# Probabilities of the first sequence transposed by DMA, on the queue that also loads

## What was changed

Sequence 0's T steps vanish from TensorE, ScalarE and VectorE; SyncE issues a DMA transpose for each row tile of sequence 0, as for the others. The first four loads of gate and up weights, which stood ahead of everything in SyncE's order, are issued after the transpose of tile 11. The waits on T follow. The list `FIRST` keeps its T words, which no engine answers to any more.

```diff
--- before.py
+++ after.py
@@ -102,14 +102,13 @@
 NU = len(UNITS[0])
 UNIT = [{x: n for n, x in enumerate(units)} for units in UNITS]
 
-TBANKS = [(i + 8) // 8 for i in range(NT)]
 BANK = {}
 NBANK = 0
 for _s in range(NSEQ):
     for _g, _kind, _n in STEPS[_s]:
-        if _s == 0 and _kind in ("T", "LT"):
+        if _kind == "LT":
             BANK[(_s, _kind, _n)] = NBANK
-            NBANK += TBANKS[_n] if _kind == "T" else 1
+            NBANK += 1
 
 
 def build_nc():
@@ -264,13 +263,9 @@
 
         def probs_transposed(e, s, n):
 
-
-            if s == 0:
-                banks_done(e, p_bank(s, n) + TBANKS[n])
-            else:
-                e.wait_ge(s_pt[0], 16 * ((s - 1) * 8 + n // 2 + 1))
-                if n:
-                    e.wait_ge(s_pt[1], 16 * ((s - 1) * 8 + (n + 1) // 2))
+            e.wait_ge(s_pt[0], 16 * (s * 8 + n // 2 + 1))
+            if n:
+                e.wait_ge(s_pt[1], 16 * (s * 8 + (n + 1) // 2))
 
         def banks_done(e, n):
 
@@ -332,8 +327,6 @@
         def ln_bank(n):
             return BANK[(n // NT, "LT", n % NT)]
 
-        def p_bank(s, i):
-            return BANK[(s, "T", i)]
 
 
         def prog_tensor(e):
@@ -404,16 +397,6 @@
                                              ident[:], mask[:], start=False, stop=False)
                             if ch >= jc - 2:
                                 mm.then_inc(s_sc, 1)
-                    elif kind == "T" and s == 0:
-                        e.wait_ge(s_p, s * NT + n + 1)
-                        for tb in range(TBANKS[n]):
-                            b = p_bank(s, n) + tb
-                            e.wait_ge((s_ta, s_tv)[b % 2], (b - 2) // 2 + 1)
-                            for jb in range(8 * tb, min(8 * tb + 8, n + 1)):
-                                mm = e.transpose(ps_t[b % 2][:, (jb % 8) * 128: (jb % 8) * 128 + 128],
-                                                 p_buf[:, (n % 2) * T + jb * 128: (n % 2) * T + jb * 128 + 128],
-                                                 ident[:])
-                            mm.then_inc(s_tr, 1)
                     elif kind == "LT":
                         ln_transpose(n)
                     elif kind in KINDS:
@@ -543,24 +526,11 @@
                         e.wait_ge(s_negm, i + 1)
                         if n >= 2:
 
-                            if s == 0:
-                                e.wait_ge(s_tr, p_bank(s, n - 2) + TBANKS[n - 2])
-                            else:
-                                e.wait_ge(s_pt[n % 2], 16 * ((s - 1) * 8 + n // 2))
+                            e.wait_ge(s_pt[n % 2], 16 * (s * 8 + n // 2))
                         L = (n + 1) * 128
                         e.activation(p_buf[:, (n % 2) * T: (n % 2) * T + L], ps_s[:, 0:L], AF.Exp,
                                      bias=negm[:, n % 2: n % 2 + 1], scale=SCALE,
                                      accum_out=rsum[:, n % 2: n % 2 + 1]).then_inc(s_exp, 1)
-                    elif kind == "T" and s == 0:
-                        for tb in range(TBANKS[n]):
-                            b = p_bank(s, n) + tb
-                            if b % 2 == 0:
-                                nb = min(8, n + 1 - 8 * tb)
-                                e.wait_ge(s_tr, b + 1)
-                                e.copy(kv[:, 16384:].rearrange("p (j c) -> p j c", j=NT)
-                                       [:, 8 * tb: 8 * tb + nb, (n % 4) * 128: (n % 4) * 128 + 128],
-                                       ps_t[0][:, 0: nb * 128].rearrange("p (j c) -> p j c", j=nb)
-                                       ).then_inc(s_ta, 1)
                     elif kind == "SD":
                         ln_std(n if n < 8 else n + 3, slice(n, n + 1 if n < 8 else n + 4))
                     elif kind == "CV":
@@ -678,16 +648,6 @@
                         e.wait_ge(s_nrm, i + 1)
                         e.tensor_scalar(p_buf[:, m * T: m * T + L], p_buf[:, m * T: m * T + L],
                                         rrec[:, m: m + 1], None, ALU.mult).then_inc(s_p, 1)
-                    elif kind == "T" and s == 0:
-                        for tb in range(TBANKS[n]):
-                            b = p_bank(s, n) + tb
-                            if b % 2:
-                                nb = min(8, n + 1 - 8 * tb)
-                                e.wait_ge(s_tr, b + 1)
-                                e.tensor_copy(kv[:, 16384:].rearrange("p (j c) -> p j c", j=NT)
-                                              [:, 8 * tb: 8 * tb + nb, (n % 4) * 128: (n % 4) * 128 + 128],
-                                              ps_t[1][:, 0: nb * 128].rearrange("p (j c) -> p j c", j=nb)
-                                              ).then_inc(s_tv, 1)
                     elif kind == "ST":
                         ln_stats(n)
                     elif kind == "SQ":
@@ -769,10 +729,7 @@
                     e.wait_ge(s_lnst, 32 * s)
 
                     e.wait_ge(s_exp, s * NT)
-                    if s == 1:
-                        e.wait_ge(s_tr, p_bank(0, NT - 1) + 2)
-                    else:
-                        probs_transposed(e, s - 1, NT - 1)
+                    probs_transposed(e, s - 1, NT - 1)
                     for k, buf in enumerate((scale_bc, bias_bc)):
                         e.dma_start(out=buf, in_=scr_ln[s, k].rearrange("p t -> (p t)").partition_broadcast(128)
                                     ).then_inc(s_bc[k], 16)
@@ -849,10 +806,11 @@
             load_first((4, 5, 6, 7))
             load_w(2)
             load_first(range(8, NT))
-            for n in range(4):
-                load_gu(n)
             for s in range(NSEQ):
-                for n in range(NT if s else 0):
+                for n in range(NT):
+                    if s == 0 and n == 12:
+                        for k in range(4):
+                            load_gu(k)
 
                     g = n // 4
                     if g and n % 4 == 0:
```

## What the kernel has to compute

```python
# x: (32, 2048, 1024) f32; w_qkv (1536, 1024), w_out (1024, 512), b_out (1024)
# w_gate, w_up: (3072, 1024) int32; w_down: (1024, 3072) int32
xn = layernorm(x)
q, k, v = split(xn @ w_qkv.T)                     # inner dimension 512
sim = where(causal, (q @ k.T) * 512**-0.5, -max)
a = softmax(sim) @ v @ w_out.T + b_out
h = silu(xn @ (w_gate / 127).T) * (xn @ (w_up / 127).T)
out = x + a + h @ (w_down / 127).T
```

## Where the time went without the edit

| what | value |
|---|---|
| runs | 2776.63, 2971.43, 3329.01 us |
| profiled execution | 2779.01 us, span 2777.5 us |
| cores | 2768.9 to 2777.5 us, clock 0.993 to 0.996 |
| TensorE busy, whole span | 2703.7 us (97%) |
| TensorE busy 50-100, 100-150, 150-200, 200-250 us | 42.36, 38.15, 49.40, 48.40 us |
| DMA share in the same stretches | 1.06, 0.99, 0.94, 0.94 |
| DMA share 250-300 us | 0.58 |

### Profiler output for the unedited kernel

The page is one execution under the profiler, slowest core; times in us unless marked ns, Lnnn a source line. Parts: engine busy times, 40 slices in busy tenths (PEclk is TensorE's granted clock), DMA queues, the critical chain, the costliest instruction groups (busy, mean ns, idle before and its releaser), DMA issues.

```text
span 2777.5 us, 33252 instructions; the slowest of 8 cores (2768.9 to 2777.5 us)
## 1 busy us (share of the span) xinstructions
PE 2703.7 (97%) x13096; PEld 1262.2 (45%) x13096; DVE 763.8 (27%) x1031; ACT 415.1 (15%) x526; POOL 65.1 (2%) x119
## 2 busy tenths in 40 slices
PE   6799999999999999999999999999999999999998
PEld 2355444444445444444444544444444454444443
DVE  3442311223243331122324333122333421101110
ACT  3431110110022110011012211011102211001100
POOL 3000000000000000000000000000000000000000
PEclk9999999999999999999999999999999999999999
DMA  9997633343313453343512254424350223142422
GB/s 248 114 121 147 202 124 139 113 141 125 122 20 53 147 191 124 115 138 102 174 68 35 65 182 156 143 96 146 101 192 19 40 68 125 58 151 87 126 74 86
DMA packets 159895, 324.94 MB, mean 117 GB/s; under 512 B 65696, under 2 KB 65792, under 8 KB 158464
## 3 DMA queue, kind: packets, MB, share of 16 engines
q1 hardware_dynamic: 139440, 240.96, 28.7%
q0 software_dynamic: 14256, 59.82, 9.9%
q10 hardware_dynamic: 6048, 22.02, 2.4%
HBM read 295.70 MB, written 52.48 MB: 125 GB/s over the span
## 4 chain that ended last, share of the span: by engine, by line
PE 94%; issue 2%; DVE 2%; ACT 1%; DMA 1%; another core or an unknown queue 0%; SPq 0%; DVEq 0%; ACTq 0%; POOL 0%; POOLq 0%
PE ps_s L371 32%; PE ps_s L495 18%; PE ps_u L371 16%; PE ps_u L495 6%; PE ps_s L398 4%; PE ps_u L446 4%; PE ps_u L459 4%; PE ps_u L450 3%; PE ps_u L454 3%; PE ps_s L487 3%; PE ps_u L487 1%; DMA kv<-w_qkv 0%; DVE mx L659 0%; DVE mx L661 0%
## 5 line engine op out<-in xcount | busy, mean ns | idle before, releaser
L495 PE MATMUL ps_s<-kv,wd_buf 128*128 128x512 bf16 x2304 | 505.1, 379 | 0.0
L371 PE MATMUL ps_s<-xn_fm,wu_buf 128*128 128x512 bf16 x2048 | 462.9, 379 | 0.0
L371 PE MATMUL ps_s<-xn_fm,wg_buf 128*128 128x512 bf16 x2048 | 462.9, 379 | 0.0
L495 PEld LDWEIGHTS ps_s<-kv,wd_buf 128*128 128x128 bf16 x2304 | 225.4, 98 | 271.9
L371 PEld LDWEIGHTS ps_s<-xn_fm,wu_buf 128*128 128x128 bf16 x2048 | 200.2, 98 | 240.7
L371 PEld LDWEIGHTS ps_s<-xn_fm,wg_buf 128*128 128x128 bf16 x2048 | 200.2, 98 | 240.7
L711 DVE SCALAR_TENSOR_TENSOR kv<-ps_s,sil_buf 128x1024 bf16<-128x1024 f32 x128 | 156.8, 1225 | 517.8 <-PE ps_s L371 517.3
L588 ACT ACTIVATE sil_buf<-ps_s 128x1024 bf16<-128x1024 f32 x128 | 130.9, 1023 | 1099.7 <-PE ps_s L371 1099.6
L371 PE MATMUL ps_u<-xn_fm,wg_buf 128*128 128x512 bf16 x1024 | 231.5, 379 | 0.0
L371 PE MATMUL ps_u<-xn_fm,wu_buf 128*128 128x512 bf16 x1024 | 231.5, 379 | 0.0
L734 DVE SCALAR_TENSOR_TENSOR res<-ps_s,bias,res 128x1024 f32<-128x1024 f32 x48 | 61.6, 1284 | 471.4 <-PE ps_s L495 471.4
(11 more groups left out here) (84 smaller groups left out, 1305.2 us busy)
## 6 DMA issues: line engine op xcount, KB each, us to landing
wg_buf<-scr_g SPq DMA_DIRECT2D x192, 256.0 KB, 3.0
wu_buf<-scr_u SPq DMA_DIRECT2D x192, 256.0 KB, 2.8
wd_buf<-scr_d SPq DMA_DIRECT2D x64, 768.0 KB, 4.4
res<-x_t SPq DMA_DIRECT2D x64, 512.0 KB, 3.9
out<-res POOLq DMA_DIRECT2D x64, 512.0 KB, 3.8
x_stage<-x_in SPq DMA_DIRECT2D x50, 512.0 KB, 4.5
x_stage<-x_t ACTq DMA_DIRECT2D x42, 512.0 KB, 4.4
scr_g<-w_gate POOLq DMA_DIRECT2D x6, 1024.0 KB, 72.1
```

Source lines behind the costliest of these rows:

```text
L371: mm = e.matmul(pair(j, th * 512, 512), buf[:, (hb % 4) * 1024 + dc * 128: (hb % 4) * 1024 + dc * 128 + 128], xn_fm[:, dc * T + t0: dc * T ...
L495: mm = e.matmul(pair(ob % 3, th * 512, 512), wd_buf[:, (n % 3) * H + hc * 128: (n % 3) * H + hc * 128 + 128], h_ap(hc, th * 512, 512), sta ...
```

## On the chip

The kernel now needs 3.9% more time.

The changed kernel takes 2890.85 us in the median of 5 runs (2883.59 to 3343.31), and against the kernel before the ratio is 1.0393, 95% interval 1.0378 to 1.0408: slower. Both kernels have executions that are disturbed by over 100 us, so the medians (2890.85 and 2971.43 us) don't compare; this ratio and all later ones are of undisturbed executions. The profiled execution has a span of 2882.0 us, 104.5 us over the 2777.5 us before.

The account below looks back on a forecast made before the run. Sequence 0's DMA transposes, each packet waiting for one conversion packet, were taken to bound the kernel: 2779 us, some 112 us late, 6 us won back, plus 106, gives 2885 us, range 2825 to 2940 us.

Parts of the forecast that it names:

- the sum that brings tile 7's exponential to 237 us: Sequence 0: transposes 0 to 5, 172 packets per engine; 13 pass until 165 us, 159 more need 72 us: 237 us.
- 13 packets per engine: Sequence 0's transposes on queue 1: 13 packets pass from about 121 us until 165 us.
- the other 159: Rest of the 172 packets per engine for transposes 0 to 5: at 0.45 us each they need 72 us.
- busy with input rows until 121 us: Queue 1 in sequence 0: the last input rows hold it until about 121 us, read from the 10.03 us piece.
- 0.45 us for a small conversion packet: Between 160 and 215 us conversion packets are smaller, 122 per engine, 0.45 us each; a transpose packet waits for one.
- 3.3 us for a pair: Between 120 and 160 us queues 0 and 1 take turns, one for one; each pair costs an engine 3.3 us.
- The path: Sequence 0: a tile's exponential waits for the transpose two tiles earlier, score matmuls for the exponential; tile 7 needs transposes 0 to 5.
- The forecast lateness of 112 us: After tile 7 of sequence 0 the rest starts some 112 us late: 237 us against transpose 6 at 124.09 us.
- 6 us were to be won back: After the late start, 6 us come back for the 115 blocks that TensorE no longer transposes.
- The way to the other side: Queue 1's small packets pass in bursts, a transpose lands in some 5 us: 2768 us; within 2% had chance 0.12.
- The saving of 8 to 15 us: TensorE in sequence 0 without 136 transposes: 7.6 us of work, perhaps as much again in hand-over waits.

## Afterwards

### Why the kernel got slower, and where the prediction was right and wrong

The main cause: each DMA engine takes one packet from each queue in turn, and the other queue held the weight conversions until about 234 us. Between 120 and 160 us of the changed kernel queue 0, the conversions, moved 193 packets and queue 1, the transposes, 193, though these cost the engines 0.8% of their time and the conversions 95.9%. A conversion packet kept an engine 3.2 us, and a transpose of one 128x128 block is 8.2 packets per engine. So transposes that land in 3.2 us with the engines idle took up to 98.3 us. ScalarE waited 117.3 us for four of them, since an exponential may only overwrite a buffer that has been transposed, and TensorE waited for ScalarE: it was 5.20 us busy out of 50 between 150 and 200 us. With all but the first rows of the conversions left out the changed kernel took 2771.2 us, ratio 0.998 to the kernel before, where the change as made gives 1.0393. With the packets of the gate and up conversions made small, queue 1 moved 1923 packets in 40 us instead of 193.

The Trainium skill ("DMA: Bandwidth & Descriptors", section "Queues, rings and completion order") says that each DMA engine round-robins between the queues that have work and drains a whole packet from one before it switches. This case's trace agrees: 193 against 193 packets, and 1922 against 1923 with packets of a tenth of the duration.

The step of the prediction that failed is the sum that brings tile 7's exponential to 237 us. It let 13 packets per engine through until 165 us and then priced the other 159, as one backlog, at 0.45 us each. The runs showed three things in its place:

- The turns began earlier. Queue 1 was said to be busy with input rows until 121 us. In the changed kernel it moved 111, 98 and 97 packets between 68 and 100, 100 and 120, 120 and 140 us, and by 165 us 433, that is 27 per engine and not 13. The kernel before did wait 10.03 us for input rows, but for stragglers.
- The later packets were cheaper. 0.45 us for a small conversion packet was worked out over 160 to 215 us, which mixes both kinds; by itself the small kind is 0.26 us. With all conversion packets small, 1922 pairs passed in 40 us, which is 16 x 40 / 1922 = 0.33 us for a conversion packet and a transpose packet together.
- There was no single backlog. A transpose is issued only when scores, exponential and normalization are done, and transpose 4 also waits for the first group's product with V, which waited 19.6 us for transpose 3. So queue 1 moved nothing between 197 and 211 us; transpose 4 was issued at 206.91 us, and its first packet passed some 4 us later.

With the first two terms as measured, one backlog would have put tile 7 at 165 + (172 - 27) x 0.33 = 213 us, an estimate. It came at 237.81 us, which leaves some 25 us for the third, 14 of them the stretch without a packet. That the sum of 237 us came so near is luck: these errors cancel.

Point by point, the rest:

- That packets pass one for one, with 3.3 us for a pair while gate and up are converted, was forecast from 192 and 194 packets of the kernel before, where queue 1 held loads. It held for transposes: 3.2 us for the conversion packet.
- The path (two probability buffers, so that tile 7's exponential hangs on transposes 0 to 5) held as far as it went; the link from the product with V to transpose 4 was missing. The forecast lateness of 112 us was counted from a transpose at 124.09 us; the exponential itself started at 127.88 us before, and was 109.9 us late. After it 6 us were to be won back, and 5.4 us were: 3.7 us up to tile 15 and 1.7 us behind it.
- The forecast of 2885 us was set on an execution of 2779 us, a ratio of 1.038; the measured ratio is 1.0393 and the time 2890.85 us, in the range.
- With the input rows of tiles 9 to 15 loaded from ScalarE's queue, tile 2 came 15 us earlier and tile 7 2.5 us later, and the time stayed (ratio 1.0387). How soon the first transpose lands weighs little.
- What sets the end is better put as the end of the conversions. With DMA transposes for tiles 8 to 15 only, the first of which is issued at 142 us, the time was 2832.93 us (ratio 1.0206), and tile 12 started at 232 us. With small conversion packets the first transposes land soon, but the profiled execution won only about 8 us (a span of 2873.6 against 2882.0 us): the later transposes have more packets, and the conversions lasted until about 260 us.
- The way to the other side, transposes that pass in bursts and land in some 5 us, did not come. With hardly any conversions they did land in 3.6 us in the median, and even then the ratio is 0.998, where the kernel with TensorE transposes and as few conversions has 1.0. The saving of 8 to 15 us is not shown; what the two ratios leave for it is some 5 us, within their intervals.
- The first loads of gate and up weights, moved behind transpose 11, are no cause: the kernel before with these loads alone moved gave a ratio of 1.0001.

One side effect is small. TensorE's granted clock was 0.57 and 0.50 in the two stretches between 100 and 200 us (0.50 is its lower level, 1.2 GHz), while it had 7.64 and 5.20 us of work in 50. Eight matmuls on the chain at 228.44 us took 3.50 us, and eight of the same shape at 233.71 us took 1.73 us. Such losses lie inside the 109.9 us.

### What to carry to other kernels

Before a transfer moves onto a DMA queue, count its packets and look at the duration of one packet in the other queues at that time: packets per engine times that duration is a first estimate of its latency, however few bytes it has. Here that gives 24.7 x 3.2 = 79 us for the first two transposes; they took 105 us, from the first issue at 68.94 to 174.2 us, and 98 us where the input rows of tiles 9 to 15 were loaded from another queue (73.54 to 171.4 us). A DMA transpose has many tiny packets, so it suffers most beside a bulk conversion with large ones, and a latency measured in a quiet stage says nothing about it. Then look for what has to land before the next transfer may even be issued: such links leave the queue empty while the bulk goes on. Smaller bulk packets made each turn ten times cheaper here, but won about 8 of 104.5 us; leaving the bulk transfer out took the loss away. Holding all transposes back until the bulk transfer ends was not tried.

### What the runs showed of the hardware

- Two queues with a full backlog moved packets in a ratio of one to one within 1% (193 to 193; 192 to 192; 1922 to 1923), whether the shares of engine time were 95.9% and 0.8% or 94.3% and 17.3%.
- Which form a conversion's transfer has decides its packets: contiguous 512 rows of 4 KB gave packets of 3.2 us (4.23 MB in 193 packets, 22 KB each), every other row of the same array gave packets of 0.943 x 16 x 40 / 1922 = 0.31 us (3.71 MB, 1.9 KB each). That is 88% of the bytes in 40 us, but beside transposes that took 17.3% of the engines and not 0.8%.
- The input rows were mostly through by 60 us and only stragglers kept the last of them: the kernel before with the first gate and up loads moved also waited 11.0 us for them, while queue 1 moved only 41 packets in all between 60 and 120 us, less than one per engine in 20 us. Why these stragglers took so long is open.
- A transpose that finds its queue empty beside a full conversion queue starts late: transpose 4, issued at 206.91 us, moved its first packet after 211 us, and transpose 8 of the kernel that has DMA transposes for tiles 8 to 15 only, issued at 141.69 us, moved none before 148 us. With the engines idle a whole transpose lands in 3.2 us.
